# Two attention batches' value products in one run, in a fused attention and feed-forward layer on eight cores

**Profile.** One profiled execution on the slowest core, in us unless ns is written; L12 is line 12 of the kernel. 1 busy time (PEld: TensorE's weight loads), 2 busy tenths in 40 slices (PEclk: granted clock), 3 DMA queues, 4 the chain that ended last, 5 costly groups with the idle time before them and its releaser, 6 DMA issues.

```text
span 4650.1 us, 66489 instructions; the slowest of 8 cores (4638.5 to 4650.1 us)
## 1 busy us (share of the span) xinstructions
PE 4417.4 (95%) x23032; PEld 1622.8 (35%) x23032; DVE 3158.0 (68%) x3209; ACT 2875.2 (62%) x3154; POOL 200.2 (4%) x385
## 2 busy tenths in 40 slices
PE   6999999978999999989999999898999998999997
PEld 2333333323333333323333333233333333444443
DVE  4767776656888888788877777888877773330111
ACT  2667777766677777765677777675677774212221
POOL 0000000000000000000000000000000000000000
PEclk8999999989999999999999999999999999999999
DMA  7433333345666666757766666577666667798885
GB/s 205 134 95 104 107 93 76 74 109 102 132 139 135 136 136 138 143 123 145 148 140 140 138 138 138 133 146 145 139 140 138 138 136 151 146 182 154 152 152 124
DMA packets 180483, 621.00 MB, mean 134 GB/s; under 512 B 17472, under 2 KB 56512, under 8 KB 130240
## 3 DMA queue, kind: packets, MB, share of 16 engines
q0 software_dynamic: 54432, 396.39, 47.4%
q1 hardware_dynamic: 125728, 220.38, 16.5%
HBM read 959.58 MB, written 53.48 MB: 218 GB/s over the span
## 4 chain that ended last, share of the span: by engine, by line
PE 84%; DVE 7%; ACT 4%; issue 3%; DMA 2%; DVEq 0%; ACTq 0%; SPq 0%; POOLq 0%
PE psF L902 36%; PE psS L444 11%; PE psO L462 10%; PE psF L861 8%; PE psF L338 5%; PE psF L357 5%; PE psF L953 5%; ACT wtil L77 2%; DVE acc L500 1%; PE psF L468 1%; DVE acc L501 1%; PE psF L395 1%; PE psF L770 1%; PE psF L719 1%; DMA wring<-wb 1%
## 5 line engine op out<-in xcount | busy, mean ns | idle before, releaser
L77 ACT ACTIVATE wtil<-psS,rk 128x1024 bf16<-128x1024 f32 x2048 | 2163.7, 1112 | 806.0 <-PE psS L444 738.7
L902 PE MATMUL psF<-fb,wring 128*128 128x512 bf16 x8192 | 1877.1, 380 | 2.0 <-ACT fb L77 1.3
L902 PEld LDWEIGHTS psF<-fb,wring 128*128 128x128 bf16 x8192 | 753.3, 98 | 1078.3 <-issue 254.4
L500 DVE TENSOR_TENSOR acc<-acc,wtil 128x1024 f32<-128x1024 f32 x722 | 884.7, 1225 | 249.0 <-ACT wtil L77 191.1
L501 DVE TENSOR_TENSOR acc<-acc,wtil 128x1024 f32<-128x1024 f32 x722 | 884.6, 1225 | 77.0 <-DVE acc L500 1.4
L444 PE MATMUL psS<-qring,kring 64*128 64x512 bf16 x3072 | 480.8, 384 | 83.0 <-ACT wtil L77 82.6
L918 DVE SCALAR_TENSOR_TENSOR tmp<-tmp,psF 128x512 f32<-128x512 f32 x256 | 174.8, 683 | 491.3 <-ACT tmp L77 491.3
L462 PE MATMUL psO<-wtil,vring 128*64 128x512 bf16 x3072 | 485.8, 394 | 0.3 <-DVE oacc L564 0.3
L861 PE MATMUL psF<-ln,wring 128*128 128x512 bf16 x2048 | 461.3, 381 | 9.7 <-DVE tmp L872 9.2
L77 ACT ACTIVATE tmp<-psF,he 128x512 f32<-128x512 f32 x256 | 176.4, 689 | 333.9 <-PE psF L902 333.9
L74 POOL DMA_DIRECT2D wring<-wb x360 | 189.9, 528 | 3495.1 <-PE psS L444 2276.7
(11 more groups left out here) (108 smaller groups left out, 2352.0 us busy)
## 6 DMA issues: line engine op xcount, KB each, us to landing
wring<-wb POOLq DMA_DIRECT2D x360, 1024.0 KB, 9.3
kring<-K_sc SPq DMA_DIRECT2D x192, 256.0 KB, 5.1
vring<-V_sc SPq DMA_DIRECT2D x192, 256.0 KB, 6.7
xrb<-xr SPq DMA_DIRECT2D x64, 512.0 KB, 3.9
xTb<-xT POOLq DMA_DIRECT2D x18, 1024.0 KB, 11.1
K_sc<-kblk SPq DMA_DIRECT2D x16, 1024.0 KB, 5.1
V_sc<-vblk SPq DMA_DIRECT2D x16, 1024.0 KB, 13.1
io<-xT SPq DMA_DIRECT2D x32, 256.0 KB, 9.0
```

The source lines that it names most:

```text
L77: return self.emit("act", lambda e: e.activation(out, in_, func, **more), waits)
L500: d = E("dve", lambda e: e.tensor_tensor(dst, dst, wt[:, 0:1024], ALU.add), [sig[0]] + self.now("dve"))
L902: i = e.matmul(self.psF[bk][:], wt[:, ic * 128:(ic + 1) * 128], src[:, ic * QT:(ic + 1) * QT], start=(ic == 0), stop=(ic == NCH - 1))
```

**Starting point.**

| | us |
|---|---|
| median of 3 timed runs | 4653.88 |
| the profiled execution, and the span of its slowest core | 4651.71, 4650.1 |
| TensorE busy | 4417.4 (95%) |
| VectorE busy | 3158.0 (68%) |
| ScalarE busy | 2875.2 (62%) |

**Reference program.**

```python
q, k, v = (proj(Wq), proj(Wk), proj(Wv))          # 16 heads of 64
scores = jnp.einsum('bhqd,bhkd->bhqk', q, k) * SCALE
w = jax.nn.sigmoid(scores)
w = w / (w.sum(axis=-1, keepdims=True) + EPS)
out = jnp.einsum('bhqk,bhkd->bhqd', w, v)
...
h = jax.nn.silu(_tlin(x, w1_w, w1_s)) * _tlin(x, w2_w, w2_s)
h = jax.nn.gelu(_tlin(h, h1_w, h1_s), approximate=False)
h = jax.nn.gelu(_tlin(h, h2_w, h2_s), approximate=False)
return _tlin(h, w3_w, w3_s)
```

**Patch.** The value products are kept in a list, and the list is emptied behind the scores of every second batch, so that eight value matmuls (sixteen matmuls where the sums are made on TensorE) stand in one run. The additions of a batch are still emitted behind the scores of the next one. What follows both, `done`, is called by whichever of the two is emitted last. The three `wtil` buffers stay.

```diff
-        w = self.wn % 3
+        w, even = self.wn % 3, self.wn % 2 == 0
...
         s_tok = t
-        prev, self.pend = self.pend, None
-        if prev is not None:
-            prev()
+        self.w_free[w] = []
+        if even:
+            self.run_pv()
+        self.run_adds()
+        rec = {}
...
             t = E("pe", mm, [sig[1]] + v_w + (self.o_free if first else []) + fw)
+            self.w_free[w].append(t)
             if evac is not None:
                 evac(t)
-            d = None
-            if add is not None:
-                d = add(self.wtil[w], sig)
-            self.w_free[w] = [t] + ([d] if d else [])
-            done(t, d)
-        self.pend = pv
+            if add is None or "d" in rec:
+                done(t, rec.get("d"))
+            rec["t"] = t
+
+        def sums():
+            rec["d"] = add(self.wtil[w], sig)
+            self.w_free[w].append(rec["d"])
+            if "t" in rec:
+                done(rec["t"], rec["d"])
+        self.pvs.append(pv)
+        if add is not None:
+            self.adding.append(sums)
         return s_tok
 
+    def run_pv(self):
+        pvs, self.pvs = self.pvs, []
+        for pv in pvs:
+            pv()
+
+    def run_adds(self):
+        adding, self.adding = self.adding, []
+        for sums in adding:
+            sums()
+
     def att_close(self):
 
-        prev, self.pend = self.pend, None
-        if prev is not None:
-            prev()
+        self.run_pv()
+        self.run_adds()
```

More of the change, by code:

```diff
@@ L1024, in build @@
         self.r_ok = {}
-        self.pend, self.steps, self.ticks = None, [], 0
+        self.pvs, self.adding, self.steps, self.ticks = [], [], [], 0
         self.ln_ready = [None, None]
```

**Forecast.** TensorE was taken to bound the merged stages, busy for 4417.4 of 4650.1 us. Saving 61 us at shape changes and giving back 5 us for uneven scores led to 4598 us, range 4570 to 4635.

**After the run.** Change in run time: +0.47%.

The changed kernel took 4675.64 us (median; 4672.60 to 4677.37 in six runs); the kernel before took 4653.61 to 4654.07 us in three runs beside it. The ratio is 1.0047, with a 95% interval from 1.003 to 1.0063: about 22 us slower, where 56 us less was predicted. In some runs of both kernels and of the experiments the cores of one die or of both ran slower at a lower granted clock; every time in this document is of the other runs, or of cores on a die that was not slowed.

What follows compares the result with a forecast made beforehand.

Steps and rivals of the forecast that it cites:

- The saving at shape changes: TensorE in the merged stages: five shape changes instead of six per two batches, about 0.12 us saved per pair, 61 us.
- What is given back: Scores after a batch without values come 0.56 us sooner, while ScalarE needs 2.12 us per batch; 5 us taken off the saving.
- The waits of before as a bound: TensorE's waits for ScalarE ahead of scores, only 48.5 and 57.5 us in two long stretches, set against the uneven spacing.
- The way to the other side: Uneven spacing makes scores wait about 0.3 us per pair, 154 us, less 61 saved: about 4745 us; slower by over 2%: 0.05.
- The buffers: Weight buffers between ScalarE's sigmoids and the value products: each still free a batch ahead; no cost given.

**Why the prediction was wrong.**

**The main cause.** The change made the kernel 22 us slower because it spaced the score matmuls unevenly. A batch now has either no value products behind its scores (odd) or those of two batches (even), and the even scores come 2.37 us behind the odd ones instead of 2.92 us, before ScalarE has emptied the second half of the score banks. A batch's scores are two pairs of matmuls, one for each half; the second pair of the even scores then waits 0.22 us on the mean in 330 batches, 72 us, more than the 63 us that the paired value runs save: 9 us lost where 63 could be won. Of the rest, some 8 us stand in the runs of other work, whose cause was not found, and an estimated 6 to 8 us are the lower granted clock of the slowest core (0.981; the seven others had 0.984 to 0.986). With ScalarE's sigmoids cut to half their columns in both kernels, the same change made the kernel 48 to 49 us faster, and the step between the pairs was back at 0.234 us. With the even batches moved two matmuls of other work later, the changed kernel took 4632 to 4638 us, 39 us less by the medians.

**The saving at shape changes: right.** The prediction had one change of shape of about 0.12 us saved per pair of batches, 61 us in all. The runs of value products went from 2 x 0.555 us to 0.987 us, 0.123 us per pair, 63 us for 512 pairs, and going from scores straight to projections cost no more than going to values had (0.538 and 0.536 us for a run of scores). The Trainium skill has the rule, without a time for it: a change of tiling mode drains TensorE ("TensorEngine Tiling (Array Packing)", section Tiling Modes, Key Properties). The trace agrees as far as it shows: each change costs 0.09 to 0.12 us.

**What is given back: wrong, and this step decided.** The prediction saw that the even scores would come 2.4 us after the odd ones, compared that with the 2.12 us that ScalarE needs for a batch, and gave back 5 us. The comparison left out both ends. In the changed kernel an odd batch's scores start at 2511.36 us; its sigmoids begin at 2511.91, 0.55 us later, since the first pair must come out first, and end at 2514.03; the next matmuls into the second half start at 2514.18. From score start to the next use of that half this is 2.81 us (2.37 + 0.44). The even batch asks for it 2.37 + 0.23 = 2.60 us after the odd score start, so its second pair is held for 0.21 us without any other work on ScalarE. In 63 of the batches the step between the pairs was over 0.6 us; in 50 of these a 0.69 us activation stood directly ahead of the odd batch's sigmoids, which began 0.75 us instead of 0.55 us behind their scores. At the old spacing the second pair asked 2.92 + 0.23 = 3.15 us after: a slack of 0.34 us, which the 0.55 us by which the even scores came sooner used up.

**The waits of before as a bound: wrong.** TensorE's small waits for ScalarE ahead of the scores, 48.5 and 57.5 us in the two long stretches of the kernel before, were read as a sign of room. They were measured at even spacing, and they say nothing of how close the other batches came. The same view also hid the loss: it rose by 8 us only, since of a typical step of 0.44 us between the pairs the first pair's duration of 0.39 us counts as busy.

**The way to the other side: the right mechanism, with a size that was too large.** As the strongest way to be wrong the prediction had scores waiting 0.3 us for ScalarE in every pair, 154 us. It was 0.22 us, in the 330 of 512 pairs that have one item of eight matmuls between odd and even scores; with sixteen there is next to no wait (0.238 us between the pairs). Uneven spacing without the paired products (odd batches of the kernel before moved three matmuls later) took 4753.88 us, 100 us more than the kernel before, 81 us of it in the runs of scores.

**The buffers: right.** The prediction held that the weight buffers come free early enough. In the trace of the changed kernel no wait of ScalarE ahead of a sigmoid ends with a value product. Moving the even batches two matmuls later won 39 us without making any value product earlier, which a buffer bound would not allow.

What stays open: moving the even batches three matmuls later, with the other work's short steps ahead of the batch on ScalarE, took 4671 to 4673 us and won next to nothing. The even scores' stall was gone there too (0.234 us), but odd scores and the other work waited instead. Three things set that run apart from the one with two matmuls: the third matmul, the order of the short steps, and some 40 batches more that were moved (285 instead of 245). They were not tried apart. Its granted clock was lower as well (0.980 to 0.982, where the changed kernel's median is 0.984), by an estimate 15 us at most. Why the runs of other work took 8 us more in the changed kernel, and 20 us more with the batches moved by two, is open too.

**What to carry to other kernels.**

When work is moved from one interval to the next, the sum of a loop's time is not the only term: each interval must still hold the other engine's whole turn, from the start of the matmuls that fill the banks to the next use of the last bank (2.81 us here, of which the second pair's own later start gives back 0.23), not its busy time (2.12 us). Before pairing runs to save a switch, measure that turn against the shortest interval that results, and even the spacing out with other work if it does not fit. And read stalls shorter than a matmul's duration (0.39 us here) from the starts of instructions, since busy time and the view of waits both hide most of them.

**What was not expected of the hardware.**

Stalls in 326 even batches, 72 us in all, raised TensorE's waits in the two long stretches by only 8 us (106.0 to 114.2): in 260 of them the step between the pairs stayed below 0.45 us, of which the first pair's duration fills 0.39.

The saving itself was expected, and the traces show it more closely. Within a run of one shape the second group of four value matmuls takes 0.43 us (0.987 - 0.555), that is two pairs at 0.216 us each; the prediction had estimated 0.44. A full 128x512 matmul of other work also takes 0.216 us from start to start (median), so two value matmuls on the two halves of the array ran at the price of one. From the last matmul of other work to the first of the scores the step is 0.312 us, 0.096 us more.
